# Four split steps in layer 1, tree level by DMA, and a reordered half step

**Trace summary.** How to read it: one execution, slowest core, us unless ns; L and a number is a source line. 1 busy time by engine, 2 the same in 40 slices (tenths; PEclk the granted TensorE clock), 3 DMA queues, 4 the chain that set the end, 5 groups by cost and what they waited for, 6 DMA issues and landing times.

```text
span 945.3 us, 17955 instructions
## 1 busy us (share of the span) xinstructions
PE 881.0 (93%) x3551; PEld 650.2 (69%) x3551; DVE 765.0 (81%) x2391; ACT 691.3 (73%) x2347; POOL 773.2 (82%) x582
## 2 busy tenths in 40 slices
PE   0289999999999999999999999999999999999989
PEld 0157777777777777777777777777777777777753
DVE  4068888889888888898888889988888899888893
ACT  2058777787878777878787778787877777877762
POOL 7768899888888999988889989887777877777772
PEclk9999999999999999999999999999999999999999
DMA  6031222222112222221122222211222222102000
GB/s 175 13 105 51 75 75 75 73 72 71 32 50 70 73 74 73 74 71 34 46 69 74 73 74 74 74 38 37 67 71 71 71 71 71 47 29 66 1 1 0
DMA packets 41436, 58.13 MB, mean 61 GB/s; under 512 B 7265, under 2 KB 16033, under 8 KB 41410
## 3 DMA queue, kind: packets, MB, share of 16 engines
q1 hardware_dynamic: 37314, 55.76, 18.6%
q0 software_dynamic: 4096, 2.11, 1.4%
HBM read 54.79 MB, written 3.05 MB: 61 GB/s over the span
## 4 chain that ended last, share of the span: by engine, by line
PE 53%; DVE 26%; issue 14%; POOL 4%; DVEq 2%; DMA 0%; ACT 0%
PE bank L836 38%; DVE acc L721 18%; PE bank L774 12%; POOL rows L331 4%; DVE pair L587 4%; DVE cur_low L598 2%; DVE parts L721 1%; DVEq L718 1%; PE bank L879 1%; DVEq L240 0%; PE bank L866 0%; PE bank L867 0%; DVE sum L629 0%; PE bank L874 0%; DVEq L707 0%
## 5 line engine op out<-in xcount | busy, mean ns | idle before, releaser
L521 ACT ACTIVATE parts<-bank,x 128x128 f32<-128x128 f32 x2048 | 584.8, 385 | 143.5 <-PE bank L836 140.1
L721 DVE SCALAR_TENSOR_TENSOR acc<-bank,x,acc 128x128 f32<-128x128 f32 x1792 | 485.6, 343 | 97.2 <-PE bank L836 96.0
L836 PE MATMUL bank<-w_high,cur_high 128*128 128x512 f32 x1024 | 440.5, 430 | 10.9 <-DVE acc L721 10.0
L836 PE MATMUL bank<-w_low,cur_high 128*128 128x512 f32 x1024 | 401.4, 392 | 0.0
L836 PE MATMUL bank<-w_high,cur_low 128*128 128x512 f32 x992 | 389.1, 392 | 0.0
L352 POOL TENSOR_TENSOR half<-parts 128x1024 f32<-128x1024 f32 x127 | 307.1, 2418 | 92.4 <-DVE parts L721 91.9
L836 PEld LDWEIGHTS bank<-w_high,cur_high 128*128 128x128 f32 x1024 | 192.5, 188 | 105.9 <-DVE acc L721 29.3
L836 PEld LDWEIGHTS bank<-w_low,cur_high 128*128 128x128 f32 x1024 | 193.0, 188 | 48.8 <-issue 14.8
L836 PEld LDWEIGHTS bank<-w_high,cur_low 128*128 128x128 f32 x992 | 186.4, 188 | 41.8
L352 POOL TENSOR_TENSOR half<-half 128x512 f32<-128x512 f32 x127 | 165.5, 1303 | 10.0
L378 POOL DMA_INDIRECT rows_next<-table_dram,ids_next x96 | 92.5, 963 | 17.5 <-issue 7.0
(11 more groups left out here) (77 smaller groups left out, 485.8 us busy)
## 6 DMA issues: line engine op xcount, KB each, us to landing
shifts<-x_scratch SPq DMA_DIRECT2D x155, 256.0 KB
x<-x_scratch SPq DMA_DIRECT2D x31, 256.0 KB, 2.9
x_scratch<-turned SPq DMA_DIRECT2D x31, 64.0 KB, 1.5
rows_next<-table_dram,ids_next POOLq DMA_INDIRECT x96
wt<-w_top_dram SPq DMA_DIRECT2D x2, 512.0 KB, 8.9
x_scratch<-turned SPq DMA_DIRECT2D x31, 32.0 KB, 1.8
rows<-table_dram,ids_sb POOLq DMA_INDIRECT x32, 2.4
w_sb<-w_ab_dram SPq DMA_DIRECT2D x1, 256.0 KB
```

What stands on the lines that cost most here:

```text
L521: ins = nc.scalar.activation(parts[q][ab][:, at:at + N2], act_bank[ab][:, i * N2:(i + 1) * N2], ACT.Copy, scale=x0[u][:, h, 2 * q + ab:2 * ...
L721: nc.vector.scalar_tensor_tensor(out=dst, in0=dve_bank[e % 2 * 2 + ab][:, i * N2:(i + 1) * N2], scalar=x0[u][:, h, 2 * q + ab:2 * q + ab + ...
L836: return nc.tensor.matmul(dst[:], cur_half[u][:, cols], w1_half[:, fields], **flags)
```

**Timings so far.**

| What | Value |
| --- | --- |
| measured time, median of 3 | 951.88 us |
| profiled execution, and its span | 947.22 us, 945.3 us |
| PE busy | 881.0 us (93%) |
| VectorE (DVE) busy | 765.0 us (81%) |
| ScalarE (ACT) busy | 691.3 us (73%) |
| GpSimd (POOL) busy | 773.2 us (82%) |
| chain that ended last | PE 53%, DVE 26%, issue 14% |
| POOL subtraction for a low part, L363 | 1294 ns each, 62 of them |
| POOL indirect transfer, L378 | 963 ns each, 96 of them |
| ACT high part of a product, L461 | 657 ns each, 62 of them |
| POOL waits for `parts` of VectorE | 91.9 us in 40 waits |

**Task.**

```
e = stack([tbl_f[ids[:, f]] for f in range(32)], axis=1)      # (512, 32, 32) = b, field, d
prev = e
for W in (filter_0, filter_1):                                 # (32*32, 128), (32*128, 128)
    z = einsum('bhd,bmd->bhmd', e, prev).reshape(b, h*m, d)
    prev = relu(einsum('bpd,pn->bnd', z, W)); outs.append(prev)
z = concatenate(outs, axis=1).sum(-1)                          # (512, 256)
h = relu(concat([z, dense_ctx]) @ W_top1 + b_top1)
h = relu(h @ W_top2 + b_top2);  y = h @ W_top3
```

**Change tried.** All four whole steps of layer 1 are split now, so the fp32 products of steps 3 and 4 become three fp32r products each. ScalarE makes two more high parts and GpSimd two more low parts per chunk. The tree's first level is done by two transfers that add one half of `parts` to the other; GpSimd issues them and does the other two levels and the last sum of two halves itself, which VectorE did. ScalarE then copies that total with the relu. VectorE makes the half step's product in its second slot (4) and its low part first in the fourth (12); step 3 moves to slot 8. The transpose for the next chunk and its copies move to slots 0, 4 and 5, since it uses the half step's bank.

```diff
-TREE = 3
-LEFTS = 2
+TREE = 2
-SPLIT = (1, 2)
-DVE_PAIR = {0: (1,), 4: (2, 3), 8: (0,), 12: (4,)}
+SPLIT = (1, 2, 3, 4)
+DVE_PAIR = {0: (1,), 4: (2, 0), 8: (3,), 12: (4,)}
-ACT_PAIR_HIGH = {5: 1, 13: 2}
+ACT_PAIR_HIGH = {4: 1, 8: 2, 13: 3, 16: 4}
-PE_PRODUCT = {17: 1, 19: 3, 21: 0, 23: 4, 24: 2}
+PE_PRODUCT = {17: 1, 19: 2, 21: 3, 22: 0, 24: 4}
-ACT_TURN, PE_TURN, ACT_TURNED = 1, 6, 8
-ACT_LEFT, DVE_TOTAL, DVE_FOLD = 20, 24, 28
+ACT_TURN, PE_TURN, ACT_TURNED = 0, 4, 5
+ACT_TOTAL, DVE_FOLD = 20, 24
...
+            def add_halves(pair_no, q, whole):
+                pool.wait_ge(act_prod, (pair_no + 1) * (2 * EACH))
+                pool.wait_ge(mac, (pair_no + 1) * (2 * MACS))
+                nc.gpsimd.tensor_tensor(mark[:], mark[:], mark[:], ALU.subtract)
+                width = EACH * HG * N2 // 2
+                for ab in range(2 if whole else 1):
+                    nc.gpsimd.dma_start(parts[q][ab][:, 0:width], parts[q][ab][:, width:2 * width],
+                                        accum_op=ALU.add).then_inc(added[ab], 16)
...
+                pool.wait_ge(added[t % 2], (pair_no + 1) * 16)
+                src = parts[t // 2 % 2][t % 2]
+                nc.gpsimd.tensor_tensor(half[t % 2][:], src[:, 0:512], src[:, 512:1024], ALU.add).then_inc(tree, 1)
+                pool.wait_ge(tree, tile * TREE + 1)
+                nc.gpsimd.tensor_tensor(left[:, t % DC, :, :].rearrange("p l n -> p (l n)"),
+                                        half[t % 2][:, 0:256], half[t % 2][:, 256:512], ALU.add).then_inc(tree, 1)
+            def sum_left(chunk):
+                pool.wait_ge(tree, (chunk + 1) * (DC * TREE))
+                pool.wait_ge(total_rectified, chunk + 1)
+                nc.gpsimd.tensor_tensor(total.rearrange("p (t n) -> p t n", t=DC), left[:, :, 0, :], left[:, :, 1, :],
+                                        ALU.add).then_inc(totalled, 1)
...
             def block_body(k, next_block, one_after):
-                for t in range(tiles if next_block else tiles - 1):
-                    if t % DC == DC - 1 and (next_block or t < tiles - DC - 1):
-                        pair_lows(k * CPB + t // DC + 2, (0,))
+                for t in range(0, tiles, 2):
+                    whole = next_block or t < tiles - 2
                     if t % DC == 0 and (next_block or t < tiles - DC):
-                        pair_lows(k * CPB + t // DC + 1, range(1, len(SPLIT)))
-                    sum_parts(k * CPB + t // DC, k * (tiles // 2) + t // 2, t)
+                        pair_lows(k * CPB + t // DC + 1, (2, 3))
+                    add_halves(k * (tiles // 2) + t // 2, t // 2 % 2, whole)
+                    for s in (t, t + 1):
+                        if (next_block and s < rows_at) or (one_after and s > rows_at):
+                            for f in late[s]:
+                                gather(f)
+                    if t % DC == 2 and (next_block or t < tiles - DC - 2):
+                        pair_lows(k * CPB + t // DC + 2, (0, 1))
+                    for s in (t, t + 1) if whole else (t,):
+                        sum_parts(k * CPB + t // DC, k * (tiles // 2) + t // 2, s)
+                        if s % DC == DC - 1:
+                            sum_left(k * CPB + t // DC)
...
-        def act_left(act, c, u, pairs_before):
-            act.wait_ge(tree, (c + 1) * (DC * TREE))
+        def act_total(act, c, pairs_before):
+            act.wait_ge(totalled, c + 1)
             act.wait_ge(paired, pairs_before)
-            nc.scalar.copy(x4_bank[:].rearrange("p (t n) -> p t n", t=DC),
-                           left[u][:, :, 0, :]).then_inc(left_copied, 1)
+            nc.scalar.activation(x4_bank[:], total, ACT.Relu).then_inc(total_rectified, 1)
...
-                            if slot == DVE_TOTAL and not (first and u == 0):
-                                dve_total(dve, c - 1, 1 - u)
                             if not (last and u == UNROLL - 1):
+                                if slot == DVE_LOW16:
+                                    dve_low16(dve, c + 1)
                                 for step in DVE_PAIR.get(slot, ()):
                                     dve_pair(dve, c + 1, 1 - u, step, turn=not last)
-                                if slot == DVE_LOW16:
-                                    dve_low16(dve, c + 1)
```

More of the change, by code:

```diff
@@ L40 @@
 CPAIRS = DC // 2
-TREE = 3
-LEFTS = 2
+TREE = 2
+LAST_TREE = 3
 STEPS = 5
-SPLIT = (1, 2)
-DVE_PAIR = {0: (1,), 4: (2, 3), 8: (0,), 12: (4,)}
+SPLIT = (1, 2, 3, 4)
+DVE_PAIR = {0: (1,), 4: (2, 0), 8: (3,), 12: (4,)}
 PAIR_ORDER = [step for steps in DVE_PAIR.values() for step in steps]
-ACT_PAIR_HIGH = {5: 1, 13: 2}
+ACT_PAIR_HIGH = {4: 1, 8: 2, 13: 3, 16: 4}
 ACT_HIGH16, DVE_LOW16 = 9, 12
-PE_PRODUCT = {17: 1, 19: 3, 21: 0, 23: 4, 24: 2}
+PE_PRODUCT = {17: 1, 19: 2, 21: 3, 22: 0, 24: 4}
 PRODUCT_ORDER = list(PE_PRODUCT.values())
@@ L94, in dlrm_tower @@
         shifts = [sb(f"shifts_{i}", [P, STEPS, COLS]) for i in range(2)]
-        pair = [sb(f"pair_{i}", [P, COLS]) for i in range(STEPS - 1)]
+        pair_low = [sb(f"pair_low_{i}", [P, COLS], FP32R) for i in range(STEPS - 1)]
+        raw = [sb(f"pair_{i}", [P, COLS]) for i in range(4)]
+        pair = [raw[i % 4][:] for i in range(STEPS - 1)]
         pair_high = {step: sb(f"pair_high_{step}", [P, COLS], FP32R) for step in SPLIT}
-        pair_low = {step: sb(f"pair_low_{step}", [P, COLS], FP32R) for step in SPLIT}
         pair16_hl = sb("pair16_hl", [P, COLS], FP32R)
@@ L116, in dlrm_tower @@
         parts = [[sb(f"parts_{i}{j}", [P, EACH * HG * N2]) for j in range(2)] for i in range(2)]
-        half = sb("half", [P, 1024 + 512])
+        half = [sb(f"half_{i}", [P, 512]) for i in range(2)]
+        mark = sb("mark", [P, 1])
         sum2 = sb("sum2", [P, BLOCKS, DC, N2])
@@ L125, in dlrm_tower @@
         dense_sb = sb("dense_sb", [DENSE, B])
-        z1 = sb("z1", [P, B])
+        z1 = x4[0]
         free = w1_sb[:].rearrange("p h n -> p (h n)")
@@ L131, in dlrm_tower @@
         z1_half = free[:, (H1 + H2) // P * B:][:, 0:BLOCKS * 2 * P].rearrange("p (k h b) -> p k h b", k=BLOCKS, h=2)
-        lefts = free[:, 0:LEFTS * DC * 2 * N2].rearrange("p (i t l n) -> p i t l n", i=LEFTS, t=DC, l=2)
-        left = [lefts[:, i, :, :, :] for i in range(LEFTS)]
+        left = free[:, 0:DC * 2 * N2].rearrange("p (t l n) -> p t l n", t=DC, l=2)
+        total = free[:, DC * 2 * N2:DC * 3 * N2]
         z2, y_sb = pair[1], pair[0][0:1, 0:B]
@@ L215, in dlrm_tower @@
         act_prod = sem("act_prod")
+        added = [sem("added_a"), sem("added_b")]
         tree = sem("tree")
-        left_copied = sem("left_copied")
-        left_free = sem("left_free")
+        totalled = sem("totalled")
+        total_rectified = sem("total_rectified")
         folded = sem("folded")
@@ L361, in pair_lows @@
                     pool.wait_ge(pair_high_done, (c - 1) * len(SPLIT) + i + 1)
-                    pool.wait_ge(multiplied, products_before(c, step))
-                    nc.gpsimd.tensor_tensor(pair_low[step][:], pair[step - 1][:], pair_high[step][:].bitcast(FP32),
+                    nc.gpsimd.tensor_tensor(pair_low[step - 1][:], pair[step - 1], pair_high[step][:].bitcast(FP32),
                                             ALU.subtract).then_inc(pair_low_done, 1)
@@ new lines, in block_body @@
+                    for s in (t, t + 1) if whole else (t,):
+                        sum_parts(k * CPB + t // DC, k * (tiles // 2) + t // 2, s)
+                        if s % DC == DC - 1:
+                            sum_left(k * CPB + t // DC)
+                        if next_block and s == rows_at:
+                            pool.wait_ge(gathered, (k + 1) * (F * 16))
+                            nc.gpsimd.tensor_copy(
+                                rows[:, bass.ds(k + 1, 1), :, :].rearrange("p o f d -> p (o f d)"),
+                                rows_next[:].rearrange("p f d -> p (f d)")).then_inc(rows_ready, 1)
+                            if one_after:
+                                fetch_ids(k + 2)
+                                pool.wait_ge(rows_ready, k + 2)
@@ L407, in _ @@
             pool.wait_ge(first_gathered[0], (F - LAST_TABLES) * 16)
             pool.wait_ge(first_gathered[1], LAST_TABLES * 16)
-            nc.gpsimd.memset(half[:, 0:1], 0.0).then_inc(rows_ready, 1)
+            nc.gpsimd.memset(mark[:], 0.0).then_inc(rows_ready, 1)
+            pool.wait_ge(rows_ready, 1)
             fetch_ids(1)
@@ L412, in _ @@
                 gather(f)
-            pair_lows(1, (0,))
+            pair_lows(1, (0, 1))
             with pool.Fori(0, BLOCKS - 2) as k:
@@ L449, in act_x4 @@
             nc.scalar.copy(x4_bank[:], x4[u][:]).then_inc(x4_ready, 1)
-        def act_left(act, c, u, pairs_before):
-            act.wait_ge(tree, (c + 1) * (DC * TREE))
+        def act_total(act, c, pairs_before):
+            act.wait_ge(totalled, c + 1)
             act.wait_ge(paired, pairs_before)
```

(49 more changed lines are left out.)

**Forecast.** VectorE was taken to set the pace in a chunk's first half, TensorE in its second. 22 us gained less 12 us lost gave 10 us off: 940 us, 922 to 964 in 8 of 10 cases.

**Effect.** The edit saved 3.8% of the run time.

The changed kernel takes 913.03 us (median of 4 runs, 912.5 to 914.43), against 948.96 us for the kernel before in the same comparison: a ratio of 0.9624, with a 95% interval of 0.9574 to 0.9673. The profiled execution has a span of 910.6 us.

What follows compares the result with a forecast made beforehand.

Steps and rivals of the forecast that it cites:

- TensorE's side: Second half of a chunk, layer 1's products: two more split steps and an earlier low part save 0.7 us a chunk, 22 us.
- VectorE's side: First half of a chunk: VectorE waits 0.3 to 0.5 us a chunk for the transpose's copy, about 12 us lost.
- Splits and low part, 22 us: TensorE at layer 1: 0.32 us a chunk from two split steps, about 0.4 us from the half step's earlier low part.
- VectorE's total, which goes, stood in slack and gives nothing: VectorE in its second half of a chunk: removing the total there saves no time.
- The half step's product early costs 12 us: Slot 4: the product needs the transpose's bank free, copy ending 469.1 to 469.3 us; VectorE waits 0.3 to 0.5 us a chunk.
- GpSimd stays ahead by about a microsecond at step 3's low part: GpSimd, at an estimated 0.96 us per transfer issue, stays about a microsecond ahead where TensorE needs that low part.

Runs made afterwards that it cites:

- two splits: Steps 3 and 4 put back as plain fp32 products, with only steps 1 and 2 split, against the changed kernel: 915.35 us.

**Why the prediction was wrong.**

The main cause of the measured gain is the order of VectorE's work, not the cheaper products: with the fold, the half step's product and the low part back in their old places, and all else kept, the kernel took 937.05 us, so these places carry 24 of the 34 to 36 us. Two of the three do it. The low part of the half step first in its slot is worth 13.5 us (with it behind step 4's product the kernel took 926.56 us), and the fold in slot 24 instead of 28 is worth 11 us (put back alone: 924.11 us). The half step's early product is worth nothing (912.63 us with it back in slot 8).

The prediction was 940 us, 22 us of gain on TensorE less 12 us lost on VectorE. TensorE's side held. VectorE's side failed: the half step's product cost nothing where 12 us were forecast, and the fold's move, which the sum left out, gave 11 us. Point by point:

- **Splits and low part, 22 us: these terms held.** The forecast was 0.32 us a chunk for two plain products made split ones, and about 0.4 us for the wait at the first product of layer 1. The low part's order measured 13.5 us. For the splits, TensorE takes 6.47 us from slot 19 to slot 25 in the median chunk of the changed kernel and 6.80 us with the two products plain, 0.33 us more. When VectorE's old order is kept, 9.9 us are left with the splits and the rest; that this is all theirs was not shown. In the new order undoing the splits costs only 2.3 us, chiefly because with them GpSimd's low parts come late in a few chunks, among them one of 28.1 and one of 27.2 us where the others take some 25.6 us; the mean from slot 19 to slot 25 is 6.67 us, 0.2 us above the median. The Trainium skill, "FP8 and Floating Point Precision", section "TensorE Precision Notes", says that true fp32 takes four passes through the array. The trace agrees in direction: 0.86 us for the plain product and 0.70 us for three fp32r products.

- **VectorE's total, which goes, stood in slack and gives nothing: this step failed, by 11 us.** The total is the last sum of two halves, which VectorE made in slot 24 and GpSimd makes now. It does seem to have stood in slack, though no run puts it back alone: behind it VectorE waited another 1.53 us for TensorE in a chunk of the kernel before. But the diff puts the fold, which adds the total to the block's sum, in the place that the total left, out of slot 28, and the prediction read past that constant. In slot 28 the fold stood between VectorE's low part and its accumulations, and held a bank that ScalarE's copy of the next fields needs. ScalarE waited for it 10.7 us before the change, and again 10.5 us in the run with the fold put back, in which TensorE waited 11.6 us for ScalarE where it had waited for ScalarE not at all.

- **The half step's product early costs 12 us: this step failed too.** VectorE was to wait 0.3 to 0.5 us in each chunk for the copy of the transpose. It waited 3.0 us in all, 0.1 us a chunk: the copy ended at 478.88 us and the product began at 478.92 us. The forecast had the copy end 1.0 to 1.2 us after the start of the first product in slot 4 (468.11 us before); it ended 0.66 us after it (478.22 us). Why ScalarE came to it sooner stays open. The fold's move does not show as the reason: with the fold back in slot 28 the copy ends 0.66 us after that product's start as well, and this wait of VectorE is 0.4 us in all. What the early product does cost (0.19 us a chunk, at TensorE's wait for VectorE before slot 13) comes back elsewhere. ScalarE no longer waits for it (31.6 us in the list of waits before), and TensorE's wait for ScalarE before slot 16 goes (0.95 to 0.68 us).

- **Waits of TensorE for ScalarE were left out of the sum.** They stood in the list of waits of the kernel before, 22.1 us in 59 waits of up to 0.4 us. ScalarE was busy only 73% of the span and seemed to have room. It was late because VectorE handed it two things late: TensorE's wait is 11.6 us with the fold put back, 12.1 us with the half step's product put back and 23.7 us with all three places as before. In the changed kernel it is gone.

- **GpSimd stays ahead by about a microsecond at step 3's low part: right in kind, less in size.** The low part ended 0.6 us before TensorE's product (the median of 31 chunks), and in 7 of them TensorE waited for it, 6.6 us in all. The issue of a transfer took 1.07 us, estimated at 0.96 us. The prediction counted 254 transfers; the trace has 127, and with 254 the stated account would have filled GpSimd more than before, not less. The transfers do make the room: with additions on GpSimd in their place the kernel took 986.06 us.

**What to carry to other kernels.**

When two engines take turns at setting the pace, look for work that one does in the other's stretch: moving an operation from a tight slot to one in which its engine waits anyway gained 11 us without making anything cheaper. Read what a freed slot is filled with, not only what leaves it, and follow the short waits that an engine with room to spare causes back to whoever handed it its input late. And where one operation releases a consumer, put it first among its neighbours: swapping two VectorE operations of 0.69 us was worth 13.5 us.

**What the runs showed of the hardware.**

The adding transfers of 512 KB took 1.07 us to issue and 4.9 us (median) from issue to landing. The mean busy share of the DMA engines rose from 0.23 before to 0.64 after in the stretch from 200 to 400 us. The mean times of ScalarE's and VectorE's work did not rise with it: ScalarE's scaling took 385 ns before and 381 ns after, VectorE's accumulation 343 and 342 ns. GpSimd's gathers of table rows did slow down: they landed after 4.5 us (median) beside the adding transfers, and after 2.4 us with additions in the transfers' place.

In the changed kernel GpSimd stood idle for 2.84 us at the turn of its loop over blocks, with no wait that the profile shows, and a late low part followed that cost TensorE 2.17 us:

```profile
277.95 1.30 POOL L363 TENSOR_TENSOR w_sb<-w_sb 128x512 f32<-128x512 f32 x1
282.10 2.50 POOL L372 TENSOR_TENSOR pair_low<-pair,pair_high 128x512 fp32r<-128x512 f32 x2 [2.84 <-issue]
```

The Trainium skill, "Runtime: NRT & Kernel Launch", section "Instruction fetch mechanics", says that a taken branch to code outside the fetched window makes the engine wait for a fetch. The gap stands where a taken branch is: in the changed kernel and all six of its variants a gap without a wait is there, 1.49 us (additions in place of the transfers) to 4.10 us (two splits), and none stands where the changed kernel leaves the loop. But no run here shows the fetch itself, and a gap of 1.89 us in code without a branch, at 530 us, remains unexplained.
